# Ordering quads in twos and packing the products inside field groups in a DLRM tower on one core

### Which function is being tuned?

```python
e = jnp.stack([tbl_0[ids[:, 0]], tbl_1[ids[:, 1]], ..., tbl_39[ids[:, 39]]], axis=1)
vi = e[:, _I_IDX, :]          # _I_IDX, _J_IDX = np.triu_indices(40, k=1)
vj = e[:, _J_IDX, :]
z = jnp.einsum('bke,kef,bkf->bk', vi, W, vj)      # W: 780 x 32 x 32
h = jnp.concatenate([z, dense_ctx], axis=1)
h = jnp.maximum(h @ W_top1 + b_top1, 0.0)         # 796 x 512
h = jnp.maximum(h @ W_top2 + b_top2, 0.0)         # 512 x 256
y = h @ W_top3                                    # 256 x 1
```

### Which lines change?

The kernel now takes quads in twos: transform, MLP steps (if any), transform, then two sums, and side work is given to every second quad. The products inside a group no longer have a quad each with one field idle; those of four groups are packed into three full quads and those of groups 0 and 1 into two, 53 quads per chunk for 55. In the last chunk two groups are looked up and eight gathered, where it was three and seven. At the start the weight loads move from ScalarE's queue to SyncE's, the rounding of the tables and the one-hot units come in another order, and the first two units are made from the 32-bit ids.

```diff
...
-QUADS = GROUPS * (GROUPS + 1) // 2
-TOTAL = CHUNKS * QUADS
...
-KT = -(-QUADS // PER_KT)
...
+
+
+def plan_quads():
+
+
+    def inside(g, rs):
+        others = [q for q in range(Q) if q not in rs]
+        return [(r, (g, g, tuple(sorted(rs[at + 1:] + others)))) for at, r in enumerate(rs)]
+
+    def packed(a, b, c, d):
+        a, b, c, d = inside(a, [0, 1, 2]), inside(b, [3, 0, 1]), inside(c, [2, 3, 0]), inside(d, [1, 2, 3])
+        return [dict(a + b[:1]), dict(b[1:] + c[:2]), dict(c[2:] + d)]
+
+    quads = []
+    for g in range(1, GROUPS):
+        quads += [{r: (g, c, tuple(range(Q))) for r in range(Q)} for c in range(g)]
+        if g == 1:
+            a, b = inside(0, [0, 1, 2]), inside(1, [2, 3, 0])
+            quads += [dict(a[:2] + b[:2]), dict(a[2:] + b[2:])]
+        elif (g - 1) % Q == 0:
+            quads += packed(*range(g - Q + 1, g + 1))
+    return quads
+
+
+QUAD = plan_quads()
+QUADS = len(QUAD)
+TOTAL = CHUNKS * QUADS
+KT = -(-QUADS // PER_KT)
+assert QUADS % PER_KT < PER_KT and sum(len(qs) for quad in QUAD for _, _, qs in quad.values()) == PAIRS
+
+
+def groups_of(n):
+    return {g for entry in QUAD[n].values() for g in entry[:2]}
+
+
+def first_quad(g):
+    return next(n for n in range(QUADS) if g in groups_of(n))
+
+
+def last_quad(g):
+    return [n for n in range(QUADS) if g in groups_of(n)][-1]
+
+
+def halves_of(n):
+
+    halves = []
+    for half in range(2):
+        there = [(r, QUAD[n][r][1]) for r in (2 * half, 2 * half + 1) if r in QUAD[n]]
+        if len(there) == 2 and there[0][1] == there[1][1]:
+            halves.append([(there[0][1], there[0][0], there[1][0])])
+        else:
+            halves.append([(c, r, r) for r, c in there])
+    assert all(halves)
+    return halves
+
 
 
 ROW_SLOTS, ET_SLOTS, PROD_SLOTS = 6, 13, 3
 PAIR_BANKS = 3
...
 
-SPLITS = [(0, 0), (1, 0), (0, 1), (1, 1), (2, 0), (2, 1)]
-
-ROUNDS = [(0, 0), (1, 0), (0, 1), (1, 1), (2, 0), (2, 1)]
+SPLITS = [(0, 0), (0, 1), (1, 0), (1, 1), (2, 0), (2, 1)]
+
+ROUNDS = [(0, 0), (0, 1), (1, 0), (1, 1), (2, 0), (2, 1)]
 
...
-HOT_COUNT = (3, 3, 2, 3)
+HOT_COUNT = (3, 3, 2, 2)
...
-def quad(n):
-    g = max(g for g in range(GROUPS) if g * (g + 1) // 2 <= n)
-    return g, n - g * (g + 1) // 2
-
-
-def quad_of(g, c):
-    return g * (g + 1) // 2 + c
+def batches(steps):
+
+    tiles = {}
+    for step in steps:
+        tiles.setdefault(step[1:4], []).append(step)
+    cut = []
+    for tile in tiles.values():
+        starts = list(range(0, len(tile) - 1, 2))
+        cut += [tile[a:b] for a, b in zip(starts, starts[1:] + [len(tile)])]
+    return cut
...
 def plan_sides():
 
 
-    sides = {(t, n): [] for t in range(CHUNKS) for n in range(QUADS)}
+    sides = {at: [] for at in range(0, TOTAL, 2)}
     for u in range(UNITS):
-        sides[0, u // 3].append(("hot", 2, u))
+        if u >= HOT_SLOTS:
+            sides[0].append(("hot", 2, u))
     for t in range(CHUNKS):
-        mlp = [("mlp",) + step for step in MLP_STEPS] if t > 0 else []
-        ahead = [[("hot", h, u) for u in range(UNITS)] for h, (t_, _) in enumerate(HOTS) if t_ == t + 1]
+        mlp = [("mlp", t - 1) + step for step in MLP_STEPS] if t > 0 else []
+        ahead = [[[("hot", h, u)] for u in range(UNITS)] for h, (t_, _) in enumerate(HOTS) if t_ == t + 1]
         first = LAYERS[0][0] * LAYERS[0][1]
-        work = mlp[:first] + sum(ahead[:1], []) + mlp[first:] + sum(ahead[1:], [])
-        costs = [SIDE_COST[item[0]] for item in work]
-        a, b = SIDE_QUADS[t > 0]
+        work = batches(mlp[:first]) + sum(ahead[:1], []) + batches(mlp[first:]) + sum(ahead[1:], [])
+        costs = [sum(SIDE_COST[item[0]] for item in block) for block in work]
+        a, b = (t * QUADS + n for n in SIDE_QUADS[t > 0])
+        cycles = [at for at in sides if a <= at < b]
         done = 0
-        for n in range(a, b, SIDE_STEP):
-            share = sum(costs) * min(1.0, (n + SIDE_STEP - a) / (b - a))
-            while done < len(work) and (sum(costs[:done + 1]) <= share + 1e-6 or n + SIDE_STEP >= b):
-                sides[t, n].append(work[done])
+        for cycle, at in enumerate(cycles):
+            share = sum(costs) * (cycle + 1) / len(cycles)
+            while done < len(work) and sum(costs[:done]) + costs[done] / 2 <= share:
+                if sides[at] and work[done][0][0] == "mlp":
+                    break
+                sides[at] += work[done]
                 done += 1
         assert done == len(work)
     return sides
...
-SIDE_COST = {"mlp": 0.9, "hot": 0.7}
-SIDE_QUADS = [(12, 54), (3, 53)]
-SIDE_STEP = 2
+SIDE_COST = {"mlp": 0.9, "hot": 0.82}
+SIDE_QUADS = [(8, QUADS - 1), (3, QUADS - 1)]
...
-SHORTENED_AT = {(t, max(0, n - 5)): h for h, (t, n) in FIRST_UNIT.items() if h > 2}
-assert len(SHORTENED_AT) == len(HOTS) - 3
+SHORTENED_AT = {at - 4: h for h, at in FIRST_UNIT.items() if h > 2}
...
-                engine.wait_ge(multiplied, 2 * (t * QUADS + quad_of(GROUPS - 1, g) + 1))
-
-        def group_there(engine, t, g):
-            if g < HOT_COUNT[t]:
-                engine.wait_ge(hot_drained, hots_until(t, g))
-            else:
-                engine.wait_ge(transposed, gathered_until(t, g))
+                engine.wait_ge(multiplied, 2 * (t * QUADS + last_quad(g) + 1))
+
+        def groups_there(engine, t, n):
+
+            for g in sorted(groups_of(n)):
+                if first_quad(g) == n and g < HOT_COUNT[t]:
+                    engine.wait_ge(hot_drained, hots_until(t, g))
+                elif first_quad(g) == n:
+                    engine.wait_ge(transposed, gathered_until(t, g))
...
+            def load_weights(a, b):
+                for (from_, to), loaded in list(zip(LOADS, w_loaded))[a:b]:
+                    sp.dma_start(weights[:, from_:to, :], wt[:, from_:to, :]).then_inc(loaded, 16)
+
+            def load_table(g):
+                sp.dma_start(raw_parts[g], hot_table[:, g]).then_inc(hot_table_loaded[g], 16)
+
             sp.dma_start(idx[:], ids).then_inc(ids_loaded, 16)
             sp.dma_start(base[:], bases).then_inc(ids_loaded, 16)
+            load_table(0)
             load_ids(0)
-            sp.dma_start(raw_parts[0], hot_table[:, 0]).then_inc(hot_table_loaded[0], 16)
+            load_table(1)
             load_ids(1)
-            for g in range(1, HOT_GROUPS):
-                sp.dma_start(raw_parts[g], hot_table[:, g]).then_inc(hot_table_loaded[g], 16)
+            load_weights(0, 1)
+            load_table(2)
+            load_weights(1, 2)
             for t in range(CHUNKS):
-                load_dense(t)
                 for h in range(2, len(HOTS)):
                     if max(0, HOTS[h][0] - 1) == t:
 
-                        sp.wait_ge(ids_short, h if h > 2 else 1)
+                        if h == 2:
+                            sp.wait_ge(hot_made, UNITS)
+                        else:
+                            sp.wait_ge(ids_short, h)
                         load_ids(h)
+                    if h == 2 and t == 0:
+                        load_weights(2, len(LOADS))
+                load_dense(t)
...
-            def load_weights(a, b):
-                for (from_, to), loaded in list(zip(LOADS, w_loaded))[a:b]:
-                    act.dma_start(weights[:, from_:to, :], wt[:, from_:to, :]).then_inc(loaded, 16)
-
-            load_weights(0, 1)
+            round_part(0, 0)
+            round_part(0, 1)
             shorten(0)
-            round_part(0, 0)
-            load_weights(1, 2)
+            round_part(1, 0)
             shorten(1)
-            round_part(1, 0)
-            round_part(0, 1)
-            load_weights(2, len(LOADS))
             round_part(1, 1)
-            round_part(2, 0)
-            round_part(2, 1)
             for dst, src in ((w1s, w1), (w2s, w2), (w3s, w3), (b1s, b1), (b2s, b2)):
                 act.dma_start(dst[:], src).then_inc(mlp_loaded, 16)
             drain_hot(0)
+            round_part(2, 0)
             shorten(2)
             drain_hot(1)
+            round_part(2, 1)
...
-                if u == 0:
+
+                short = h > 0 or u >= 2
+                if h == 0 and u == 0:
+                    dve.wait_ge(hot_ids_loaded[0], 16)
+                    dve.wait_ge(code_built, 1)
+                elif u == (2 if h == 0 else 0):
                     dve.wait_ge(ids_short, h + 1)
-                    if h == 0:
-                        dve.wait_ge(code_built, 1)
                 wait(dve, hot_used, h * UNITS + u - HOT_SLOTS + 1)
-                dve.tensor_scalar(hot[:, (h * UNITS + u) % HOT_SLOTS], ids16[:, h % 2], code[:, u:u + 1], None,
-                                  ALU.is_equal).then_inc(hot_made, 1)
+                dve.tensor_scalar(hot[:, (h * UNITS + u) % HOT_SLOTS], ids16[:, h % 2] if short else ids32[:, :, :],
+                                  code[:, u:u + 1], None, ALU.is_equal).then_inc(hot_made, 1)
...
             rest(0, 0)
             for u in range(2):
                 make_unit(0, u)
```

(168 more changed lines are left out.)

### What did one profiled run look like?

One profiled execution on the slowest core, in us unless ns is written; L12 is line 12 of the kernel. 1 busy time (PEld: TensorE's weight loads), 2 busy tenths in 40 slices (PEclk: granted clock), 3 DMA queues, 4 the chain that ended last, 5 costly groups with the idle time before them and its releaser, 6 DMA issues.

```text
span 1144.6 us, 11082 instructions
## 1 busy us (share of the span) xinstructions
PE 759.5 (66%) x4752; PEld 198.3 (17%) x4752; DVE 581.2 (51%) x576; ACT 69.3 (6%) x85; POOL 444.2 (39%) x471
## 2 busy tenths in 40 slices
PE   3200381747666782967669872687778696999999
PEld 0000120112111120211112210121122121222223
DVE  3100181646556761545546662445566595777750
ACT  3000110000000000001001000001011000000001
POOL 6777337343354045353253155554541405000000
PEclk9555595878889895988889896888898798999999
DMA  8000310010000100001000100001010000000000
GB/s 313 14 13 13 126 43 13 6 46 7 8 10 9 40 8 11 6 11 44 6 10 7 42 10 10 10 9 46 10 46 3 9 2 10 1 1 1 1 1 0
DMA packets 18777, 27.89 MB, mean 24 GB/s; under 512 B 8420, under 2 KB 15972, under 8 KB 17064
## 3 DMA queue, kind: packets, MB, share of 16 engines
q0 software_dynamic: 14848, 7.63, 4.4%
q1 hardware_dynamic: 2432, 13.57, 3.2%
q10 hardware_dynamic: 1448, 5.98, 1.4%
HBM read 27.14 MB, written 0.01 MB: 24 GB/s over the span
## 4 chain that ended last, share of the span: by engine, by line
PE 39%; another core or an unknown queue 30%; DVE 18%; issue 11%; ACT 1%; DMA 1%; DVEq 0%; SPq 0%; ACTq 0%
PE tps L470 17%; DVE prods L449 15%; PE zps L492 9%; PE mlp_ps L536 8%; PE mlp_ps L519 3%; PE tps L536 2%; DVE hot L394 2%; DMA zs<-in_hot_ids 1%; ACT h1s L304 0%; PE zps L479 0%; DVE parts L386 0%; ACT ids L316 0%; DVE eT L406 0%; ACT zs L297 0%
## 5 line engine op out<-in xcount | busy, mean ns | idle before, releaser
L449 DVE TENSOR_TENSOR prods<-tps,eT 128x1024 f32<-128x1024 f32 (+1 forms) x440 | 498.3, 1169 | 403.3 <-remote 242.6
L284 POOL DMA_INDIRECT rows<-in_table,idx x464 | 443.5, 956 | 519.9 <-DVE eT L406 363.0
L470 PE MATMUL tps<-eT,weights 32*128 32x512 f32 x1680 | 279.7, 707 | 210.0 <-DVE prods L449 123.2
L492 PE MATMUL zps<-prods,select 128*32 128x512 f32 x1680 | 260.1, 663 | 20.8 <-ACT zs L297 20.2
L519 PE MATMUL mlp_ps<-hot,parts 128*32 128x512 bf16 x1056 | 93.7, 424 | 129.0 <-ACT eT L330 82.7
L470 PEld LDWEIGHTS tps<-eT,weights 32*128 32x128 f32 x1680 | 75.2, 199 | 393.2 <-DVE prods L449 235.3
L394 DVE TENSOR_SCALAR hot<-ids,code 128x2048 bf16<-128x2048 int16 x88 | 63.2, 754 | 113.8 <-remote 81.3
L536 PE MATMUL mlp_ps<-zs,w1s 128*128 128x512 f32 x182 | 98.7, 654 | 21.6 <-ACT h1s L304 21.6
L492 PEld LDWEIGHTS zps<-prods,select 128*32 128x32 f32 x1680 | 36.3, 112 | 212.5 <-issue 116.0
L519 PEld LDWEIGHTS mlp_ps<-hot,parts 128*32 128x32 bf16 x1056 | 33.3, 103 | 201.5 <-ACT eT L330 86.2
L536 PEld LDWEIGHTS mlp_ps<-zs,w1s 128*128 128x128 f32 x182 | 31.7, 198 | 92.0 <-issue 64.0
(11 more groups left out here) (26 smaller groups left out, 42.4 us busy)
## 6 DMA issues: line engine op xcount, KB each, us to landing
ids<-in_hot_ids SPq DMA_DIRECT2D x10, 1024.0 KB
rows<-in_table,idx POOLq DMA_INDIRECT x464
w1s<-in_w ACTq DMA_DIRECT2D x1, 1792.0 KB
zs<-in_hot_table SPq DMA_DIRECT2D x3, 512.0 KB, 6.5
weights<-in_wt ACTq DMA_DIRECT2D x1, 1216.0 KB
zs<-in_hot_ids SPq DMA_DIRECT2D x1, 1024.0 KB
weights<-in_wt ACTq DMA_DIRECT2D x1, 960.0 KB
weights<-in_wt ACTq DMA_DIRECT2D x1, 704.0 KB
```

Source lines behind the costliest of these rows:

```text
L284: pool.indirect_dma_start(rows[:, k % ROW_SLOTS, m * EMB:(m + 1) * EMB], None, table, bass.IndirectOffsetOnAxis(ap=idx[:, g, t, m:m + 1], ...
L449: dve.tensor_tensor(prods[:, at % PROD_SLOTS, there[0]:there[-1] + 1, :], tps[:, pair, there[0] % 2:there[-1] % 2 + 1, :], eT[:, (t * GROU ...
L470: last = pe.matmul(tps[:, (2 * at + half) % PAIR_BANKS, r % 2, :], weights[part, n, :], eT[part, (t * GROUPS + g) % ET_SLOTS, :], start=Tr ...
L492: last = pe.matmul(zps[EMB * r:EMB * (r + 1), :], select[:, off:off + EMB], prods[:, at % PROD_SLOTS, r, :], start=kt < KT - 1 and n == fi ...
```

### How fast was the old version?

| what | value |
|---|---|
| time, median of 3 runs | 1148.96 us (1147.38 to 1149.58) |
| time of the profiled execution | 1146.4 us |
| its span in the profile | 1144.6 us |
| TensorE (PE) busy | 759.5 us, 66% |
| VectorE (DVE) busy | 581.2 us, 51% |
| GpSimd (POOL) busy | 444.2 us, 39% |
| granted TensorE clock, mean | 0.834 |

### Did it help?

Slower: a run takes 0.66% more time than it did.

The changed kernel takes 1158.37 us (median of 26 runs, 1151.03 to 1168.35), the kernel before 1151.94 us on the same chips (median of 26); the ratio is 1.0066, 95% interval 1.0041 to 1.0092. It is slower by 0.7%, where 1110 us, 3.4% faster, was forecast. The profiled executions differ by more than the medians: spans of 1144.6 and 1158.3 us.

A forecast was written before the change was run, and what follows sets the result against it. TensorE was taken to set the pace, starving beside gathers. Quads -20, look-up -8.5, joined work -14, extra gathers +10, start -5 made about -38 us, from 1149 to 1111 us; predicted 1110 us, range 1070 to 1135.

The forecast's parts named there:

- Those stalls I expect to stay much as they are: TensorE's starving while GpSimd issues gathers (busy 13.61 of 40 us in 680 to 720 us) would stay about the same.
- TensorE was to lose half of the gathers' time: 16 more gathers take about 20 us of GpSimd's time; TensorE loses some half of that, so 10 us come back.
- 8.5 us saved on the look-up: On TensorE, one of eleven table look-ups goes, worth 93.7 / 11 = 8.5 us.
- Two quads a chunk fewer: Two of 55 quads per chunk go, eight in all; at 2.45 us of transform and sum each, 20 us saved.
- Joined sums and steps: On TensorE, pairing sums and MLP steps saves one 0.25 us change of work in some 57 two-quad cycles, 14 us.
- The new order at the start: Counted as 5 us saved, since the gathers that hold everything up there run as before.
- The way to the other side: Saved quads lie where TensorE waits for gathers anyway; extra group stretches chunk 3 by 20 us: 1160 us; slower had 0.09.

### Why the forecast of 1110 us was wrong

The main cause: bursts of gathers (gathers that GpSimd issues one behind the other, 1.25 us apart, for one or more groups of 16) hold up TensorE, so that its signals (the semaphore updates by which it frees other engines) reach VectorE up to 42 us late, and the change makes the bursts longer. In the two chunks where it does, the kernel lost 25.5 us (chunk 2 took 283.1 us for 271.1, chunk 3 185.8 us for 172.3), and TensorE's gaps over 3 us beside their bursts grew from 58.8 to 76.5 us and from 7.6 to 24.6 us; chunks 0 and 1 gained 11.8 us. Where the long bursts were taken out of both kernels (half the gathers, each behind a memset), the change is worth 45.3 us (715.5 for 760.8 us); in the full kernels it costs 0.7% (1158.4 for 1151.9 us).

- **"Those stalls I expect to stay much as they are": this step failed.** The forecast took the stalls as a fixed background and took the work saved on TensorE off the total. TensorE idled 315 us beside bursts after the change and 296 us before, and its busy time fell by only 7.9 us. In all but three of the two kernels' 39 bursts after the start a stall (a gap over 3 us) sets in, some 6 to 18 us after the burst begins, and it mostly lasts until a few us before or after the burst's end: 672.9 to 714.7 us in the burst of 657 to 717 us, 187.1 to 205.8 in that of 160 to 200 before the change. So the length of a burst counts, not the number of gathers alone: in the changed kernel, after the start, the gaps over 3 us come to 7.1 us on the mean beside a burst of 16 gathers, 25.9 us beside one of 32 and 46.2 us beside the one of 48.
- **TensorE was to lose half of the gathers' time, so that 16 more would cost 10 us, against 8.5 us saved on the look-up: mis-sized.** The half does not follow from the window that it was read from: in 680 to 720 us before the change TensorE was idle for 26.4 us beside 25 gathers, which take 31 us at 1.25 us each. With three groups looked up in the last chunk again and all else of the change kept, the kernel took 1140.5 us, a ratio of 0.9942 for 1.0066. That is 1.24%, 14 us, after the look-up is paid, so the 16 gathers cost some 23 us (an estimate: 14 and the 8.5 us of a look-up). At the start of the last chunk the extra group made a burst of 40 us (940 to 981 us) out of one of 20; the chunk took 185.8 us for 165.3 us.
- **Two quads a chunk fewer were to save 20 us: right as work, lost as time.** With half the gathers left out and the rest spaced, transforms and sums cost 460.7 us for 484.5 us. In the full kernel they cost 536.4 us for 539.8 us, at a mean granted clock of 0.808 for 0.834 (0.99 with half the gathers, spaced). With the packing undone alone the ratio to the kernel before was 1.0117 for 1.0066, slower by only 0.5%, with intervals that overlap. The packed order wants the first groups of a chunk sooner (group 4 at quad 8, where it was quad 10), so three gather slots came free within 17 us (transposes at 656, 660 and 672 us) and GpSimd ran through three groups at once, 657 to 717 us; with the packing undone, as before the change, it ran through two, 40 us. With three groups looked up in the last chunk, chunks 0, 1 and 3 gained 17.8 us in all (2.5 + 8.3 + 7.0), and chunk 2 gave back 15.7 us.
- **Joined sums and steps were to save 14 us, about 0.25 us per two quads: the size was about right where no gather runs.** A quad of the last chunk took 2.93 us for 3.06 us, 0.27 us per two quads.
- **The new order at the start was to save 5 us: about right, but its own share is not shown.** The first transform ended at 60.7 us for 145.6 us, but TensorE then crawled beside the first burst until it ended near 130 us (17.6 us of work in 60 to 130 us). Chunk 0 took 4.5 us less, and that holds its two quads fewer as well.
- **The way to the other side was named,** 1160 us by the quads falling where TensorE waits anyway and by the extra group; it had a chance of 0.09 for anything slower. The extra group did stretch the last chunk by its full 20 us; that the sum came out so close to 1160 us is partly luck, since its picture of TensorE waiting for gathered data was wrong: VectorE's stalled multiplication at 713.39 us waited for TensorE's signal, logged at 713.30 us, of a transform that the records have over at 671 us. The window of 680 to 720 us before the change, TensorE busy 13.61 us beside GpSimd's 23.36, was read as a limit on supply instead of a disturbance that would grow with the burst.

Not settled: what in a gather holds up TensorE, whether its matmuls or only their signals run late (the ends of matmuls are modelled), and whether the interval between gathers or GpSimd's memset and wait takes the stall away. Halving the gathers at the same interval took most of it away too (856.1 us), so shorter bursts help by themselves. Why each stall begins and ends just where it does within a burst is not explained either.

### What carries over to other kernels?

An idle engine beside a busy DMA issuer isn't always waiting for the data: look which engine's signal ended the wait, and whether that engine's work is on record long before the signal; if it is, price the change by what it does to the bursts, not by the work that it saves. Work saved on an engine shows in the time only as far as its idle time doesn't grow; before packing an order tighter, ask which buffers it frees together and how long a burst that sets off. Where engines stand still beside gathers, try spacing the gathers first: here a memset behind each took a quarter off either kernel (0.7236 and 0.7473), far more than the change could give.

### What did the runs show of the hardware?

GpSimd's gathers, issued every 1.25 us, hold up TensorE from some 6 to 18 us into a burst in the changed kernel and the one before, though the DMA engines are 8 to 9% busy with 13 GB/s (680 to 720 us): in the changed kernel 62 of its 401 logged signals of finished transforms came over 3 us late, the worst 42.3 us, while none of VectorE's 359 was more than 0.01 us late. In the same kernel VectorE's standstills mostly follow from that: 327 of its 410 us in gaps over 3 us ended at a signal over 1 us late. The same 480 gathers at 1.55 to 1.6 us, each followed by a memset, leave no late signal and 106 us of gaps over 3 us for 259 us, and take 304 us off the time. The Trainium skill, in "SBUF — State Buffer", section "Who interferes with whom", says that DMA never contends with a compute engine, and puts a DMA that seems stalled by VectorE down to GpSimd, starved of the port time in which it makes descriptors; TensorE and ScalarE, it says, never wait on anyone. Here the gathers kept their pace, and TensorE gave out one matmul in 2.8 us beside them. That section is about the ports of SBUF, and whether a port has a part in this no run here shows. TensorE's granted clock went with it: 0.50, its lower level of 1.2 GHz, in 680 to 720 us, after an idle stretch that had begun at 672.9 us, and 0.99 on the mean with half the gathers, spaced.
